# A fused attention and quantised-FFN kernel on one core: the front rewritten (order of loads and gathers, weight blocks, band matrix, bias split)

## What was changed

All of it lies in the front and in what the first turns of the loop did for it; the body of the loop from turn 1 on, and the tail, stay except for the removed bias steps.

- Loads: `taps` and `len_i` go from POOL's queue to SP's, ahead of unit 0. ACT's queue starts with both weight halves, with `bqkv` and `bo_row` between them, then `wqkv`; `wo` follows after gathers. `bias_row` (256 KB) is replaced by `bias_col` (2 KB), on POOL's queue.
- Gathers: tile (0, 1) is shared by ACT (three) and SP (one), tile (1, 1) and tile (2, 1) go to POOL.
- Tables: GpSimd writes positions and diagonals as floats, the diagonals only inside the four 32x32 blocks (the rest is filled with -1), so that no mask is needed; the band matrix is five products and one reduction.
- Bias: the split is done on 128x4 tiles by VectorE (five operations), and SP writes the three rows with three small transfers. The zeroing of `bias_rows` is an ACT copy.
- Order: the first turn of the loop is written out separately on PE, ACT and DVE; 30 instead of 26 warm products.

```diff
-WARM_START = 26
+WARM_START = 30
@@ sync queue
+            def spread_bias():
+                sp.wait_ge(bias_rows_zeroed, 1)
+                sp.wait_ge(bias_part_done, len(PART_ROWS))
+                for k, row in enumerate(PART_ROWS):
+                    nc.sync.dma_start(bias_rows[row:row + 1, :], bias_part[:, k, :]) \
+                        .then_inc(bias_done[k], 16)
...
+            nc.sync.dma_start(taps[:],
+                              conv_w.rearrange("a b k -> (a b k)").partition_broadcast(P)) \
+                .then_inc(taps_loaded, 16)
+            nc.sync.dma_start(len_i[:], length.partition_broadcast(P)).then_inc(len_loaded, 16)
             load_x(0, 0)
             load_x(0, 1)
...
             gather_mix_w(nc.sync, 0, 0)
+            gather_mix_w(nc.sync, 0, 1, (JB - 1,))
             for u in range(1, UNITS):
...
-                for t in range(SUB if u > 1 else 1):
+                if u == 3:
+                    spread_bias()
+                for t in range(SUB if u > 2 else 1):
                     gather_mix_w(nc.sync, u, t)
@@ gpsimd queue
-            nc.gpsimd.iota(diag_i[:], [[-1, P]], base=TAPS // 2, channel_multiplier=1) \
-                .then_inc(iota_done, 1)
-            nc.gpsimd.iota(pos_i[:], [[1, T]], channel_multiplier=0).then_inc(iota_done, 1)
+            nc.gpsimd.iota(pos_f[:], [[1, T]], channel_multiplier=0,
+                           allow_small_or_imprecise_dtypes=True).then_inc(iota_done, 1)
+            nc.gpsimd.memset(diag_f[:], -1.0).then_inc(diag_filled, 1)
+            pool.wait_ge(diag_filled, 1)
+            for j in range(JB):
+                p = slice(j * C, (j + 1) * C)
+                nc.gpsimd.iota(diag_f[p, p], [[-1, C]], base=TAPS // 2, channel_multiplier=1,
+                               allow_small_or_imprecise_dtypes=True).then_inc(iota_done, 1)
...
+            nc.gpsimd.dma_start(bias_col[:], ffn_b.rearrange("(p k) -> p k", p=P)) \
+                .then_inc(bias_loaded, 16)
             pool.wait_ge(cond_loaded, 16)
             pool.wait_ge(mix_w_zeroed, 1)
-            gather_mix_w(nc.gpsimd, 0, 1)
+            gather_mix_w(nc.gpsimd, 1, 1)
...
-            bias_low(0)
-            residual(0)
-            bias_low(1)
+            pool.wait_ge(amax_done, SUB)
+            residual(0, 0, 1)
+            gather_mix_w(nc.gpsimd, 2, 1)
+            pool.wait_ge(prob_n_done, 1)
+            residual(0, 1, 2)
             for s in range(UNITS + 1):
                 if is_unit(s + 1):
-                    pool.wait_ge(h_round_done, SUB * (s + 2))
+                    pool.wait_ge(h_round_done if s else ysum_done, SUB * (s + 2) if s else SUB)
                     residual(s + 1, 0, 1)
@@ scalar queue, loads and first steps of the new order
+            for v in range(WBLOCKS):
+                nc.scalar.dma_start(ffn_w_f[:, SUB * v:SUB * (v + 1)], ...)
+                if v == 0:
+                    nc.scalar.dma_start(bqkv_sb[:], ...)
+                    nc.scalar.dma_start(bo_row[:, 0, :], ...)
             nc.scalar.dma_start(wqkv_f[:], ...)
+            act.wait_ge(warm_zeroed, 1)
+            nc.scalar.activation(bias_rows[:], warm[:], ACT.Copy).then_inc(bias_rows_zeroed, 1)
...
+            gather_mix_w(nc.scalar, 0, 1, range(JB - 1))
+            nc.scalar.dma_start(wo_f[:], wo).then_inc(wo_loaded, 16)
+            magnitude(0, 0)
+            magnitude(0, 1)
             copy_mix(0, 0)
             copy_mix(0, 1)
-            magnitude(0, 0)
-            magnitude(0, 1)
-            gather_unit_1((2, 3))
-            bias_high(0)
+            magnitude(1, 0)
+            magnitude(1, 1)
             scale_bq()
             copy_qk(0)
-            copy_mix(1, 0)
+            copy_v_t(0)
             exp_scores(0)
+            copy_mix(1, 0)
             copy_mix(1, 1)
-            copy_v_t(0)
@@ vector queue
+                dve.wait_ge(bias_loaded, 16)
+                for k in range(len(PART_ROWS)):
+                    if k >= 1:
+                        dve.wait_ge(bias_rest_done, k)
+                    rest = bias_col[:] if k == 0 else bias_rest[:, k - 1, :]
+                    nc.vector.tensor_copy(bias_part[:, k, :], rest).then_inc(bias_part_done, 1)
+                    if k < 2:
+                        dve.wait_ge(bias_part_done, k + 1)
+                        nc.vector.tensor_tensor(bias_rest[:, k, :], rest, bias_part[:, k, :],
+                                                ALU.subtract).then_inc(bias_rest_done, 1)
...
+                nc.vector.tensor_reduce(band[:], band_k[:].rearrange("p k q -> p q k"), AX.X,
+                                        ALU.add).then_inc(band_done, 1)
```

More of the change, by code:

```diff
@@ L212, in adaln_attn_ffn_kernel @@
         bias_rest_done = sem("bias_rest_done")
-        bias_done = sem("bias_done")
+        bias_done = [sem(f"bias_done{k}") for k in range(len(PART_ROWS))]
         bias_rows_zeroed = sem("bias_rows_zeroed")
@@ L525, in _ @@
             project_v(0)
+            scores(0)
             mix(1, 0)
             mix(1, 1)
-            scores(0)
-            for s in range(UNITS - 1):
+            transpose(0, 0)
+            transpose(0, 1)
+            turn_v(0)
+            project_qk(1, 0)
+            attend(0)
+            mix(2, 0)
+            project_out(0, 0)
+            project_qk(1, 1)
+            project_out(0, 1)
+            mix(2, 1)
+            scores(1)
+            convolve(0)
+            project_v(1)
+            for s in range(1, UNITS - 1):
                 transpose(s, 0)
@@ L998, in _ @@
                 nc.vector.memset(limit_k[:, a:a + 1], value).then_inc(limit_k_done, 1)
-            lengths()
-            iotas()
+            identities()
+            band_matrix()
             block_max(0, 0)
             block_max(0, 1)
-            scale_exponent(0)
-            limits(0)
-            quantise(0)
-            band_matrix()
+            block_limits(0)
             block_max(1, 0)
             block_max(1, 1)
-            score_max(0)
-            for s in range(UNITS):
-                if s + 1 >= WBLOCKS:
-                    gate_open(s + 1)
+            quantise(0)
+            lengths()
+            bias_parts()
+            block_limits(1)
+            floor_step(1)
+            score_max(0)
+            round_sum(1, 0)
+            softmax_inverse(0)
+            softmax_divide(0)
+            for j in range(JB):
+                softmax_turn(0, j)
+            round_sum(1, 1)
+            round_back(1)
+            residual_sum(0, 0)
+            clip_high(1)
+            clip_low(1)
+            masked_sum(0, 0)
+            residual_sum(0, 1)
+            masked_sum(0, 1)
+            score_max(1)
+            block_max(2, 0)
+            block_max(2, 1)
+            for s in range(1, UNITS):
+                gate_open(s + 1)
                 softmax_inverse(s)
```

120 lines of the change are left out of this document (35 added, 85 removed).

## The computation

```python
# 1: a 32x32 weight per batch, chosen by a list of conditions, then attention
W = weights[condition]                      # (64, 32, 32), gathered from 16 blocks
h = einsum('bct,bcd->bdt', x, W)
qkv = einsum('bsc,cf->bsf', h, Wqkv) + bqkv # q, k, v of 128 each; 32 rows attend to each other
p = softmax(q k^T / sqrt(128))
x = x + (p v) @ Wo + bo
# 2: a gate per channel, then a linear layer with both sides quantised
y = sum(x * (position < length)) / length   # a masked mean over positions, per channel
gate = sigmoid(conv1d(y, 5 taps))           # over the 32 channels of a batch
g = x * gate
out = dequant(quantize_mx(g)) @ dequant(quantize_mx(weight)).T + bias   # blocks of 32, fp8 range
x = x + out.astype(bfloat16)
```

## Where the time went without the edit

| | |
|---|---|
| time, median of 3 runs | 161.17 us (158.92 to 162.14) |
| the profiled execution's own time | 159.56 us |
| its span, first to last instruction | 157.9 us |
| PE busy | 121.3 us (77%) |
| DVE busy | 124.7 us (79%) |
| ACT busy | 66.9 us (42%) |
| POOL busy | 38.1 us (24%) |
| mean granted TensorE clock | 0.92 of full |

### Its profile

One profiled execution on the slowest core, in us unless ns is written; L12 is line 12 of the kernel. 1 busy time (PEld: TensorE's weight loads), 2 busy tenths in 40 slices (PEclk: granted clock), 3 DMA queues, 4 the chain that ended last, 5 costly groups with the idle time before them and its releaser, 6 DMA issues. The chain is left out here.

```text
span 157.9 us, 2696 instructions
## 1 busy us (share of the span) xinstructions
PE 121.3 (77%) x732; PEld 84.7 (54%) x738; DVE 124.7 (79%) x274; ACT 66.9 (42%) x158; POOL 38.1 (24%) x44
## 2 busy tenths in 40 slices
PE   6930889209997956799999999999998979046972
PEld 2400879107866825685685795697575534023330
DVE  5091059876599999899999999989999996992972
ACT  0030173033628820963772583384383366016341
POOL 5330027000003533014205505503600633002000
PEclk9995599965999999999999999999999999955699
DMA  3958503104040260430614611630740444401233
GB/s 100 348 171 303 166 8 98 45 4 138 5 138 4 70 205 4 152 119 6 148 57 97 143 34 66 141 61 4 191 75 0 65 67 69 66 4 17 49 117 149
DMA packets 11217, 14.63 MB, mean 93 GB/s; under 512 B 4146, under 2 KB 4658, under 8 KB 11202
## 3 DMA queue, kind: packets, MB, share of 16 engines
q1 hardware_dynamic: 7186, 8.62, 16.3%
q0 software_dynamic: 1920, 3.20, 13.0%
q10 hardware_dynamic: 2096, 2.64, 4.9%
HBM read 7.12 MB, written 7.34 MB: 92 GB/s over the span
## 5 line engine op out<-in xcount | busy, mean ns | idle before, releaser
L355 POOL TENSOR_TENSOR xb<-x_sb,bo_row 128x512 f32<-128x512 f32 (+1 forms) x15 | 20.5, 1368 | 50.5 <-DVE h_round L950 41.2
L420 PE MATMUL ps_qk<-xc,wqkv_f 128*128 128x256 f32 x128 | 31.9, 396 | 0.8 <-ACT xc L629 0.8
L420 PEld LDWEIGHTS ps_qk<-xc,wqkv_f 128*128 128x128 f32 x128 | 24.8, 199 | 7.2 <-issue 4.3
L407 PE MATMUL ps_mix<-mix_w,x_sb 128*128 128x128 f32 x128 | 17.2, 292 | 6.9 <-DMA mix_w<-in_L_cond_weights_dram 6.9
L407 PEld LDWEIGHTS ps_mix<-mix_w,x_sb 128*128 128x128 f32 x128 | 16.5, 208 | 7.4 <-issue 7.4
L931 DVE TENSOR_TENSOR h_floor<-h_mag,limit 128x1024 bf16<-128x1024 bf16 (+1 forms) x11 | 7.1, 643 | 15.2 <-ACT h_mag L642 14.7
L516 PE MATMUL ps_ffn<-wq_t,xq_t 128*128 128x512 bf16 x56 | 16.1, 415 | 2.4 <-ACT xq_t L694 1.6
L479 PE MATMUL ps_wo<-wo_f,o_t 128*128 128x512 f32 x30 | 15.6, 603 | 2.6 <-DVE x L840 2.1
L431 PE MATMUL ps_v<-xc,wqkv_f 128*128 128x256 f32 x64 | 15.3, 382 | 0.0
L849 DVE SCALAR_TENSOR_TENSOR masked<-pos_f,len_f,x 128x512 f32<-128x512 f32 x16 | 15.1, 941 | 0.3
L950 DVE TENSOR_TENSOR h_round<-h_sum,h_floor 128x1024 bf16<-128x1024 f32 (+1 forms) x11 | 14.4, 1308 | 1.0
(11 more groups left out here) (87 smaller groups left out, 169.2 us busy)
## 6 DMA issues: line engine op xcount, KB each, us to landing
x_sb<-in_x_dram SPq DMA_DIRECT2D x7, 512.0 KB
out_dram<-x SPq DMA_DIRECT2D x12, 256.0 KB, 2.3
out_dram<-ffn_out POOLq DMA_DIRECT2D x12, 256.0 KB, 3.5
ffn_w_f<-in_L_ffn_weight_dram ACTq DMA_DIRECT2D x2, 512.0 KB, 8.4
out_dram<-result SPq DMA_DIRECT2D x4, 256.0 KB, 2.0
mix_w<-in_L_cond_weights_dram SPq DMA_DIRECT2D x56, 4.0 KB, 1.6
wqkv_f<-in_L_attn_Wqkv_dram ACTq DMA_DIRECT2D x1, 768.0 KB, 5.3
x_sb<-in_x_dram SPq DMA_DIRECT2D x2, 256.0 KB, 6.2
```

The source lines that it names most:

```text
L355: nc.gpsimd.tensor_tensor(xb[:, u % 2, t0:t1], x_sb[:, u, t0:t1], bo_row[:].to_broadcast([P, t1 - t0, T]), ALU.add) \
L407: mm = nc.tensor.matmul(ps_mix[t][:, c, :], x_sb[:, u, t, c * P:(c + 1) * P], mix_w[:, u, t, :], start=True, stop=True)
L420: mm = nc.tensor.matmul(ps_qk[:, which, :], wqkv_f[:, c, which * D:(which + 1) * D], xc[:, u % 2, c, :], start=(c == 0), stop=(c == TC - 1))
```

## A guess before measuring

The front was taken as the bound, by late gathers and VectorE's in-order queue. 12.4 + 21.0 + 14.2 + 95.2 gave 142.8 us of span, 144.5 profiled, 145.3 us against the median; range 141.5 to 152.

## Timing with the edit

The edit saved 7.9% of the run time.

| | before | after |
|---|---|---|
| median | 160.79 us (158.92 to 162.14, 4 runs) | 148.80 us (146.47 to 149.18, 4 runs) |
| profiled execution: time, span | 159.56, 157.9 us | 149.18, 147.5 us |
| mean granted TensorE clock in it | 0.92 | 0.92 |

The ratio is 0.921, with a 95% interval of 0.899 to 0.942. Ratios with an interval, here and in the table of experiments, leave out the slow runs of each kernel, so they differ a little from the quotient of the medians (0.925 here), and a ratio without an interval is such a quotient. The forecast was 145.3 us with a range of 141.5 to 152.

The account below looks back on a forecast made before the run.

Parts of the forecast that it names:

- M: Start of the first mix in the front: forecast to move from 16.11 to 12.4 us, saving 3.7 us.
- M to the maximum of unit 1: Front from first mix to unit 1's score maximum: TensorE leads instead of VectorE, 21.0 instead of 31.0 us, 10.0 saved.
- rival 1: Front: gathers as late as before, or the clock falls as the mix begins; 150.6 us, chance 0.27.
- Turn 1: Loop turn after unit 1's maximum: without the bias work, 14.2 instead of 15.41 us, 1.2 us saved.
- the pair of `xb`: Turn 1: two GpSimd `xb` still follow each other from the maximum on, a reason for 14.2 rather than 12.9 us.
- the late attend: Turn 1: v of unit 1 computed behind `convolve` puts TensorE's attend about 1 us later.
- The rest: From the third maximum to the end of the span: nearly unchanged, last bias copy gone in turn 2 (0.2 us), 95.2 us.
- Rival 2: Loop: attend stays late by 0.5 us in each of six turns, period 13.4; 148.3 us, chance 0.13.
- signs of being wrong: Front and loop: late `h_floor`, VectorE busy up to unit 0's `negmax`, a transfer ending TensorE's mid-unit idle, or maxima over 13.1 us apart.
- What costs nothing: Loop: the three bias transfers are hidden, since SP's gathers for a unit take less than a turn of 12.9 us.
- Rivals 3 and 4: Front: late small transfers give VectorE the lead; no gain (within 2%, chance 0.05), or slower through `bias_col` (chance 0.03).
- Time against span: Whole run: 142.8 us of span became 144.5 us for the profiled execution and 145.3 us for the median.

Follow-up runs that it names:

- e1: Changed kernel with x of unit 0 ahead of taps and lengths, ACT's gathers ahead of `wqkv` and the second weight half, 34 warm products: 145.80 us, ratio 0.915.
- b1: Kernel before with the small bias split alone (`bias_col`, five small VectorE operations, three small SP transfers): 154.59 us, ratio 0.971.
- b0: Kernel before run once more, unchanged, for a second trace: 157.59 us in one run.
- b2: Kernel before with order alone changed: magnitudes ahead of the mix copies, band matrix ahead of the first quantisation: 153.33 us, ratio 0.958.
- a5: Changed kernel with the old front order: magnitudes behind the mix copies, band matrix behind the first quantisation: 152.21 us, ratio 0.960 to the kernel before.
- d1: Changed kernel with 44 warm products and GpSimd's first residual of unit 1 again released by the rounding of weight block 1: 145.75 us, ratio 0.919.
- f1: Kernel of d1 with ScalarE's two magnitudes ahead of its copies of v in turn 1: 143.46 us, ratio 0.903 to the kernel before.
- a1_warm44: Changed kernel with 44 instead of 30 warm products and nothing else: 144.62 us, ratio 0.912 to the kernel before.

## Looking back

### Why the prediction held, step by step

- **M.** Forecast 16.11 to 12.4, measured 12.99; the arrival had the right size, but the gain was read against one trace that was late. The path to it was another. I took M from SP's fifth gather at 13.4 us, less 1.0 us; that one landed at 14.5, and M was set by the fourth, at 12.9. I let the bulk end at 11.2 us; `wqkv`, the last of it, landed at 13.7, and the DMA engines had moved 238 GB/s from 2.4 to 9.2 us, not 291. So the nearness of 12.4 to 12.99 is in part luck. Whether the volume of the bulk sets that landing stays open: the runs took at most 256 KB from ahead of the fourth gather, and M was 0.7 us earlier once (e1) and the same once (b1 against b0). That ACT's gathers cannot pass the load ahead of them was wrong: they landed at 12.4, 13.1 and 13.6 us, all before `wqkv`. I had drawn it from the Trainium skill (DMA: Bandwidth & Descriptors, "Queues, rings and completion order"), which orders only how each DMA engine consumes a ring, and says that completion is not in order of issue; with the latter the trace agrees. With less ahead of them (e1) they took 2.3 us.
- **M to the maximum of unit 1.** The mechanism was right: VectorE loses the lead, shown by its 4.38 us of idle time and by b2 and a5. VectorE was ready at 21.4 us, not at 18.4; block 0 began at 12.92 behind the second weight half instead of at 10.3, and nothing came of it. Mis-sized was the length, 23.8 for 21.0 us. The step that failed is the sentence that 2.3 us of idle time would keep the clock: TensorE idled 2.99 us, the clock had fallen after about 2.3 us of them, and mix, q and k took 1.8 and 2.5 us more than at full clock. With the clock kept, 19.8 us were measured, 1.2 less than my sum. This is the clock half of rival 1; it came without late gathers, and cost about 4 us where I had priced it at 1.6 us, in the first mix alone. The edit that removes it gave 5.3 in the spans, the dip of turn 2 included.
- **Turn 1.** 14.2 forecast, 13.84 measured. Of the two reasons given, the pair of `xb` is wrong (d1) and the late attend half right: it was the late copies of v on ScalarE that delayed `h_mag` (f1). The rule that a reduction never waits for GpSimd (the Trainium skill, SBUF — State Buffer, "Who interferes with whom") agrees with the trace: the two block maxima took 1.27 us beside `xb`. The 13.5 us that I worked out by it is as near to the 13.84 as my 14.2.
- **The rest.** 95.2 us forecast from the third maximum on, measured 96.9. Rival 2 saw turns longer by 0.5 us or more, but its mechanism was not there: the dip of the clock at 53 us made two turns long, and from then on the period was 12.9 us with one turn of 13.1, without drift. Two of my signs of being wrong did show, `h_floor` of block 0 later than 12 us (12.92) and maxima further apart than 13.1 us (13.53, 13.68): the first cost nothing, the second is the clock.
- **What costs nothing.** The three bias transfers were hidden, as forecast. Rivals 3 and 4 needed a late `bias_col`; by 20 us VectorE had worked it off without a wait.
- **Time against span.** The sum gave 142.8 us of span for the profiled execution. That run measured 147.5, and the error is nearly all clock: a1_warm44, which is the changed kernel with the clock kept, has 142.2. The forecast of 145.3 for the median was 3.5 us too low, against 4.7 us in the span: I had put 2.5 us between the profiled span and the median, and this time it was 1.3, which is luck.

### What to carry to other kernels

When a wait on the path is shortened but not removed, ask first what TensorE's clock does at its end; the number of warm products has to follow the time at which the data comes, not stay as the old front had it. Here fourteen products of zeros gave 4.2 us more by the medians (2.6 by the fastest runs), beside the 12.0 of the whole rewrite. Where a queue is worked in order, look at what stands ahead of the step that the leading engine needs: two moves of order, put into the kernel before, gave 6.2 us, and taken out of the changed one cost 3.4; one more (the magnitudes ahead of v's copies) took another 0.9 us off turn 1.
